# Opening half units joined as doubles of two units, three low weight parts made on TensorE and ScalarE, prologue reordered

## The edit

- The eight half units of each of pairs 0 and 1 become four doubles of two units: each matmul still has 256 columns, but two units fill one PSUM bank of 512, and silu and the product with up run once per double. The second four doubles (d = 4 to 7) belong to pair 1. In the first unit of doubles 0 and 4, all matmuls with xn_hi come first, and those with xn_lo after them.
- The low parts of weight units 2, 3 and 4 are made on TensorE (a float32 matmul with 64 times the identity, a float16 one with minus the identity) and copied to float16 by ScalarE. GpSimd makes 0, 1, 5, 6, 7; VectorE's first is 8, and it makes 12 parts where it made 16.
- TensorE gets 28 matmuls on spare data before the first transposes and 24 after the second.
- ScalarE scales the context by tanh(g_xattn) once per pair, so that the mix is a plain multiply over both halves; the values of a pair are one instruction but for pair 0.
- The prologue of all engines is reordered: the statistics of x for pairs 2 and 3 go behind the first silus, the last step of the first second-layernorm (nm2) moves from GpSimd to VectorE, the second statistics of pair 0 go ahead of the scan of pair 1, and the routing of group 0 goes ahead of the products of doubles 4 to 7.

```diff
-POOL_LOWS = (0, 1, 2, 3, 11, 12, 18, 19)
+
+POOL_LOWS = (0, 1, 5, 6, 7, 11, 12, 18, 19)
+PE_LOWS = (2, 3, 4)
...
+        def low_banks(j):
+            if PE_LOWS.index(j) % 2:
+                return ps_up[:, 2, :], ps_h[:, 0:C]
+            return ps_gate[:, 0, :], ps_gate[:, 1, 0:C]
...
+        def units_of(d):
+            return (d % DOUBLES * 2, d % DOUBLES * 2 + 1) if d < 2 * DOUBLES else (d,)
...
+        def bank_of(ps_bank, d):
+            return ps_bank if d >= 2 * DOUBLES else ps_bank.rearrange("p (u t) -> p u t", u=2)
...
+        def act_weight_low(act, j):
+            act.wait_ge(diff_ready, PE_LOWS.index(j) + 1)
+            gu, down_part = low_banks(j)
+            nc.scalar.copy(w_lo[:, j, 0:GTOK], gu)
+            nc.scalar.copy(w_lo[:, j, GTOK:], down_part).then_inc(wl_act, 1)
+
+        def act_ctx(act, p):
+            act.wait_ge(ctx_loaded[p], 16)
+            v = ctxT[:, :, tokens(p)]
+            nc.scalar.activation(v, v, ACT.Copy, scale=tg[:, 0:1]).then_inc(ctx_ready, 1)
...
+            act.wait_ge(ident_ready, 1)
+            nc.scalar.activation(wide[:], ident[:], ACT.Copy, scale=WSCALE)
+            nc.scalar.activation(minus[:], ident[:], ACT.Copy, scale=-1.0).then_inc(wide_ready, 1)
             act.wait_ge(u_ready, 1)
             nc.scalar.activation(c_in[:], u_used[:], ACT.Exp, scale=-1.0).then_inc(keep_ready, 1)
             act_norm1(act, 0)
-            act_norm1(act, 1)
-            nc.scalar.activation(gate_hi[:], gate_w[:], ACT.Copy, scale=WSCALE).then_inc(gates_ready, 1)
             act.wait_ge(u_ready, 2)
             act_exp(act, 0)
+            act_ctx(act, 0)
+            act_norm1(act, 1)
             act_exp(act, 1)
             for j in range(4):
                 weight_high(act, j)
-            act_stats1(act, ch, 2)
-            act_stats1(act, ch, 3)
-            act_norm1(act, 2)
-            act_norm1(act, 3)
-            act_norm2(act, 0)
-            act_exp(act, 2)
-            act_x_high(act, 0)
+            nc.scalar.activation(gate_hi[:], gate_w[:], ACT.Copy, scale=WSCALE).then_inc(gates_ready, 1)
+            act_weight_low(act, 2)
+            act_ctx(act, 1)
+            act_weight_low(act, 3)
             weight_high(act, 4)
             weight_high(act, 5)
-            act_silu(act, 0, 0)
+            act_weight_low(act, 4)
...
             weight_high(act, 6)
-            act_silu(act, 1, 0)
+            act_silu(act, 0)
             weight_high(act, 7)
-            act_silu(act, 2, 0)
-            act_silu(act, 3, 0)
+            act_silu(act, 1)
+            act_stats1(act, ch, 2)
+            act_silu(act, 2)
+            weight_high(act, 8)
             act_norm2(act, 1)
-            act_silu(act, 4, 0)
+            act_silu(act, 3)
             act_x_high(act, 1)
-            act_silu(act, 5, 0)
-            act_silu(act, 6, 0)
-            act_silu(act, 7, 0)
+            act_norm1(act, 2)
             act_route_exp(act, 0)
+            act_exp(act, 2)
             for m in range(-OPEN, NU):
                 if (g := routed_at(m, 0)) is not None:
...
-                if m == -3:
-                    act_comb(act, 0)
-                if m in (-6, -5):
-                    weight_high(act, OPEN + 6 + m)
...
-                if (unit := projected_at(m)) is not None:
-                    act_silu(act, *unit)
+                if (d := projected_at(m)) is not None:
+                    act_silu(act, d)
+                if m == -6:
+                    act_ctx(act, 2)
+                if m == -4:
+                    act_comb(act, 0)
+                if m == -1:
+                    act_stats1(act, ch, 3)
+                if m == 1:
+                    act_norm1(act, 3)
                 if (n := cast_at(m)) is not None:
                     act_high(act, n)
...
+                if (p := pair_at(m, None, -1, 6)) is not None:
+                    act_ctx(act, p)
...
+        def pool_first_scale2(pool):
+
+            pool.wait_ge(var2_ready, 1)
+            nc.gpsimd.tensor_tensor(rs2[:, 0], ve2[:, 0], halfpow[:].unsqueeze(2), ALU.pow).then_inc(rs2_ready, 1)
...
             pool.wait_ge(sums_ready, 1)
             pool_weight_low(pool, 0)
             pool_weight_low(pool, 1)
+            pool_first_scale2(pool)
+            pool.wait_ge(sums_ready, 3)
+            pool_weight_low(pool, 5)
+            pool_weight_low(pool, 6)
+            pool.wait_ge(x2_ready, 2)
+            pool_weight_low(pool, 7)
+            pool_scale2(pool, ch, 1)
             pool_scale1(pool, ch, 2)
-            pool_scale1(pool, ch, 3)
-            pool_scale2(pool, ch, 0)
-            pool.wait_ge(sums_ready, 3)
-            pool_weight_low(pool, 2)
-            pool_weight_low(pool, 3)
-            pool_scale2(pool, ch, 1)
             for m in range(-OPEN, NU):
+                if m == -1:
+                    pool_scale1(pool, ch, 3)
                 if (p := pair_at(m, None, -7, -5)) is not None and p > 3:
                     pool_scale1(pool, ch, p)
...
+        def dve_first_shift2(dve):
+            dve.wait_ge(rs2_ready, 1)
+            nc.vector.tensor_tensor(nm2[:, 0], less2[:, 0], rs2[:, 0], ALU.mult).then_inc(nm2_ready, 1)
+
...
+        def dve_values(dve, ch, p, halves=slice(0, KH)):
+            dve.wait_ge(ctx_ready, p + 1)
+            dve.wait_ge(F_ready, KH * p + halves.stop)
+            f = F[:, p % 2, halves]
+            ctx_now = ctxT[:, halves, tokens(p)].rearrange("p k (s t) -> p k s t", t=T)
+            ch.link(nc.vector.tensor_tensor(f[:, :, PAIR:, 1:], f[:, :, 0:PAIR, 1:], ctx_now, ALU.mult))
...
+        def dve_mix(dve, ch):
+            num = G[:, :, PAIR:, 0:T]
+            ch.link(nc.vector.tensor_tensor(num, num, G[:, :, 0:PAIR, 0:T], ALU.mult))
...
+        def dve_prod(dve, d):
+            dve.wait_ge(silu_ready, d + 1)
+            dve.wait_ge(up_done, d + 1)
+            h = hidden_of(d)
+            nc.vector.tensor_tensor(h, h, bank_of(ps_up[:, d % 3, :], d), ALU.mult).then_inc(prod_ready, 1)
...
-            for kh in range(KH):
-                dve_values(dve, ch, 0, kh)
-                dve_scan(dve, ch, 0, kh)
+            dve_values(dve, ch, 0, slice(0, 1))
+            dve_scan(dve, ch, 0, 0)
+            dve_values(dve, ch, 0, slice(1, 2))
+            dve_scan(dve, ch, 0, 1)
             dve_sums(dve, ch, 0, 0)
             dve_sums(dve, ch, 0, 1)
             dve_inverse(dve, ch, 0)
             dve_inverse(dve, ch, 1)
-            dve_mix(dve, ch, 0)
-            dve_mix(dve, ch, 1)
+            dve_mix(dve, ch)
             dve_residual(dve, 0)
-            dve_values(dve, ch, 1, 0)
+            dve_values(dve, ch, 1)
+            dve_stats2(dve, ch, 0)
             dve_scan(dve, ch, 1, 0)
-            dve_stats2(dve, ch, 0)
-            dve_values(dve, ch, 1, 1)
+            dve_first_shift2(dve)
             dve_scan(dve, ch, 1, 1)
             dve_sums(dve, ch, 1, 0)
+            dve_x_low(dve, 0)
             dve_sums(dve, ch, 1, 1)
-            dve_inverse(dve, ch, 0, slice(0, 1))
-            dve_x_low(dve, 0)
-            dve_inverse(dve, ch, 0, slice(1, PAIR))
+            dve_inverse(dve, ch, 0)
             dve_inverse(dve, ch, 1)
-            dve_mix(dve, ch, 0)
-            dve_mix(dve, ch, 1)
+            dve_mix(dve, ch)
             dve_residual(dve, 1)
-            dve_prod(dve, 0, 0)
-            dve_weight_low(dve, 4)
+            dve_prod(dve, 0)
             dve_stats2(dve, ch, 1)
-            dve_prod(dve, 1, 0)
-            dve_prod(dve, 2, 0)
-            dve_prod(dve, 3, 0)
-            dve_weight_low(dve, 5)
-            dve_prod(dve, 4, 0)
-            dve_weight_low(dve, 6)
+            dve_prod(dve, 1)
+            dve_prod(dve, 2)
+            dve.wait_ge(gates_ready, 1)
+            nc.vector.scalar_tensor_tensor(gate_lo[:], gate_w[:], WSCALE, gate_hi[:], ALU.mult,
+                                           ALU.subtract).then_inc(gate_split, 1)
+            dve_weight_low(dve, 8)
+            dve_prod(dve, 3)
             dve_x_low(dve, 1)
-            dve_weight_low(dve, 7)
-            dve_prod(dve, 5, 0)
-            dve_prod(dve, 6, 0)
             dve_route_logits(dve, ch, 0)
-            dve_values(dve, ch, 2, 0)
-            dve_values(dve, ch, 2, 1)
-            dve_prod(dve, 7, 0)
-            dve_scan(dve, ch, 2, 0)
             dve_route_weights(dve, ch, 0)
+            dve_route_spread(dve, ch, 0)
             for m in range(-OPEN, NU):
                 if (g := routed_at(m, 0)) is not None:
...
-                if (unit := projected_at(m)) is not None:
-                    dve_prod(dve, *unit)
+                if (d := projected_at(m)) is not None:
+                    dve_prod(dve, d)
                 if m in (-4, -3):
                     dve_h(dve, m + 4)
...
+        def pe_warm(pe, count):
+
+            spare = ident[:].bitcast(F16)
+            for _ in range(count):
+                nc.tensor.matmul(ps_gate[:, 1, 0:PTOK], spare[:, 0:P], spare, start=True, stop=True)
+
```

(223 more changed lines are left out.)

30 lines of the change are left out of this document (7 added, 23 removed).

## The program it belongs to

```python
x_attn = x + tanh(g_xattn) * wkv(time_decay, time_first, k=layernorm(x), v=ctx)   # per channel, over 128 steps
out = x_attn + tanh(g_ffn) * moe(layernorm(x_attn))

# wkv, one step (aa, bb: running sums with weights relative to exp(pp))
y_t = (e1 * aa + e2 * v_t) / (e1 * bb + e2)          # e2 holds exp(u + k_t), the state decays by exp(-exp(decay))

# moe, over all 32 experts
probs = softmax(h @ gate_weight.T); top 8, scaled, cut at TAU = 0.05, renormalised -> combine (tokens x 32)
for w_gu, w_d, c_e in experts:
    g, u = split(h @ w_gu.T)                         # 96 + 96
    acc += (silu(g) * u) @ w_d.T * c_e
```

## Baseline

| what | value |
|---|---|
| median of 3 runs | 425.33 us (425.23 to 425.43) |
| the profiled execution's own time | 425.95 us |
| its span in the trace | 424.1 us |
| TensorE matmul busy | 394.9 us, 93% |
| VectorE busy | 312.1 us, 74% |
| ScalarE busy | 206.7 us, 49% |
| GpSimd busy | 37.1 us, 9% |
| granted TensorE clock, mean | 1.00 |
| TensorE busy in the first 30 us | 7.1 us |

### Its profile

How to read it: one execution, slowest core, us unless ns; L and a number is a source line. 1 busy time by engine, 2 the same in 40 slices (tenths; PEclk the granted TensorE clock), 3 DMA queues, 4 the chain that set the end, 5 groups by cost and what they waited for, 6 DMA issues and landing times.

```text
span 424.1 us, 5642 instructions
## 1 busy us (share of the span) xinstructions
PE 394.9 (93%) x2032; PEld 195.9 (46%) x2032; DVE 312.1 (74%) x566; ACT 206.7 (49%) x403; POOL 37.1 (9%) x60
## 2 busy tenths in 40 slices
PE   2059998998999999999999999999999999999996
PEld 1038853443445444444454444444444444444442
DVE  4998989999857897679566898779647554544555
ACT  5974777575657345435558245443254332233232
POOL 3450003023200000101100000100100000000000
PEclk9999999999999999999999999999999999999999
DMA  7813531236000010000000010000000010000001
GB/s 249 274 67 118 191 111 74 76 108 227 2 2 0 2 49 0 2 0 2 0 1 2 0 51 0 2 0 1 2 0 2 0 49 2 1 2 0 0 2 49
DMA packets 11452, 18.23 MB, mean 43 GB/s; under 512 B 1184, under 2 KB 7328, under 8 KB 11424
## 3 DMA queue, kind: packets, MB, share of 16 engines
q1 hardware_dynamic: 11136, 17.83, 12.5%
q10 hardware_dynamic: 288, 0.04, 0.1%
HBM read 15.77 MB, written 2.10 MB: 42 GB/s over the span
## 4 chain that ended last, share of the span: by engine, by line
PE 80%; DVE 12%; issue 3%; ACT 3%; DMA 1%; POOL 1%; DVEq 0%; POOLq 0%
PE ps_gate L789 26%; PE ps_acc L814 26%; PE ps_up L789 26%; DVE hidden L597 2%; DVE G L537 2%; DVE h_lo L451 2%; DVE G L526 2%; DVE w_lo L589 1%; DMA x_nat<-in_x 1%; DVE G L531 1%; PE ps_h L752 1%; PE ps_h L760 1%; ACT L347 1%; PE ps_h L770 1%; DVE st L494 1%
## 5 line engine op out<-in xcount | busy, mean ns | idle before, releaser
L347 ACT ACTIVATE hidden<-ps_gate 128x512 f32<-128x512 f32 (+1 forms) x104 | 58.5, 563 | 185.2 <-PE ps_gate L789 184.8
L597 DVE TENSOR_TENSOR hidden<-hidden,ps_up 128x512 f32<-128x512 f32 (+1 forms) x104 | 66.8, 645 | 96.7 <-PE ps_up L789 84.6
L789 PE MATMUL ps_gate<-xn_hi,w_hi 128*128 128x512 f16 (+1 forms) x208 | 75.9, 365 | 2.2 <-DVE xn_lo L550 1.6
L789 PE MATMUL ps_up<-xn_hi,w_hi 128*128 128x512 f16 (+1 forms) x208 | 76.0, 365 | 0.0
L789 PE MATMUL ps_up<-xn_lo,w_hi 128*128 128x512 f16 (+1 forms) x208 | 76.0, 365 | 0.0
L789 PE MATMUL ps_up<-xn_hi,w_lo 128*128 128x512 f16 (+1 forms) x208 | 76.0, 365 | 0.0
L789 PE MATMUL ps_gate<-xn_hi,w_lo 128*128 128x512 f16 (+1 forms) x208 | 76.0, 365 | 0.0
L789 PE MATMUL ps_gate<-xn_lo,w_hi 128*128 128x512 f16 (+1 forms) x208 | 76.0, 365 | 0.0
L814 PE MATMUL ps_acc<-h_hi,w_hi 128*128 128x512 f16 x192 | 72.8, 379 | 1.3 <-DVE h_lo L451 1.2
L814 PE MATMUL ps_acc<-h_lo,w_hi 128*128 128x512 f16 x192 | 72.8, 379 | 0.0
L814 PE MATMUL ps_acc<-h_hi,w_lo 128*128 128x512 f16 x192 | 72.8, 379 | 0.0
(11 more groups left out here) (112 smaller groups left out, 353.1 us busy)
## 6 DMA issues: line engine op xcount, KB each, us to landing
w_stage<-in_weights SPq DMA_DIRECT2D x24, 384.0 KB, 3.3
x_nat<-in_x SPq DMA_DIRECT2D x8, 256.0 KB, 4.8
ctxT<-in_ctx SPq DMA_DIRECT2D x8, 256.0 KB, 4.9
xT<-in_xt SPq DMA_DIRECT2D x8, 256.0 KB, 5.4
out_y<-xT SPq DMA_DIRECT2D x8, 256.0 KB, 2.1
gate_w<-in_gate ACTq DMA_DIRECT2D x1, 32.0 KB, 2.8
par<-in_params ACTq DMA_DIRECT2D x1, 4.0 KB, 2.4
```

Source lines behind the costliest of these rows:

```text
L347: nc.scalar.activation(hidden[:, n % HRING, columns(half)], ps_gate[:, e % 2, 0:width(half)], ACT.Silu, scale=GU_UNSCALE).then_inc(silu_re ...
L597: nc.vector.tensor_tensor(h, h, ps_up[:, e % 3, 0:width(half)], ALU.mult).then_inc(prod_ready, 1)
L789: last = nc.tensor.matmul(acc, w[:, j, col], xx[:, kh, tok], start=(kh == 0 and i == 0), stop=(kh == KH - 1 and i == 2))
```

## Timing with the edit

The edit hardly moved the run time (+0.42%).

| | us |
|---|---|
| before, median of 8 | 425.43 (425.19 to 426.19) |
| after the change, median of 8 | 427.64 (426.28 to 428.22) |
| ratio after to before | 1.0042, 95% interval 1.0027 to 1.0057 |
| the profiled execution of after: own time, span | 428.10, 426.3 |

A forecast was written before the change was run, and what follows sets the result against it. It took TensorE as the bound from the first gate matmul at 28.5 us to the end. Start -2.4, speed -2.5, given back +2.2 and later waits -1.0 summed to -3.7 us, thus 421.6 us, range 419.4 to 424.0.

The forecast's parts named there:

- Start: Chain to the first gate matmul: reordered statistics, nm on VectorE, no wait for xn_lo, small savings; 2.4 us earlier.
- Speed: TensorE's opening matmuls: spare matmuls and low parts may have it fast by 26 us, given 60%; likeliest 2.5 us saved.
- Waits near pair 1 and the routing: TensorE waits about 1.2 us at pair 1's normalisation and about 1 us for the routing's table load; 2.2 us given back.
- Later waits: VectorE, full from 80 to 100 us, loses four low parts and smaller work; later waits shrink by perhaps 1 us.
- The strongest way to end slower: Low parts before first normalisation late from late weights, pair 1 and routing waits 3 us or more each, opening slow: 427 us.

## Afterwards

### Why the prediction was wrong

It forecast 421.6 us, 0.9% faster than before: 2.4 us from an earlier start, 2.5 us from a full clock, 2.2 us given back at pair 1 and the routing, and 1 us from shorter later waits; measured were 427.64 us against 425.43 us for the kernel before (ratio 1.0042, 1.0027 to 1.0057), so it went the other way. The main cause is that the change made TensorE wait 3.4 us, near 60 us, for the normalisation of token pair 3, and run at half clock behind that wait.

**Start: right in kind, too large.** It said that the first gate matmul would start 2.4 us earlier, since the second statistics go ahead of a scan, a small step leaves GpSimd, and xn_lo need not be awaited. It started 1.6 us earlier (26.82 for 28.46 us). Of the missing 0.8 us, half a microsecond is ScalarE's copy of the low part of weight unit 4, which ran until 24.42 us, while the shift of the normalisation was ready at 23.9 us. And the key transposes of pair 2, which used to run in idle time ahead of the start, moved behind it, which takes back 0.5 us of the gain.

**Speed: too large.** It gave 60% to a full clock from the first gate matmul, and counted 2.5 us. TensorE was at full clock from 16.4 to 26.7 us, on the spare matmuls and the low parts, and fell to half (1.2 GHz) just as the first gate matmuls began, behind gaps of 1.9 and 0.8 us between 23.5 and 26.8 us; it came back at 30 us. So the gain was 0.9 us (1.6 for 2.5 us of half-clock cost) in the profiled execution; in three others with the same opening that cost was 1.3, 1.6 and 2.8 us. With 26 more spare matmuls in the gaps from 20.3 to 26.6 us the clock stayed up; put into a kernel with the late steps mended, they shortened the profiled span by 1.8 us and the median by 1.1 us. The Trainium skill, "TensorE: Matmul & The Clock Gate", section "HAM oscillation — how this bites in real kernels", describes a clock that falls in a long wait and makes the next stretch start slow. The trace agrees at 61 us, where the half clock behind a wait of 3.4 us cost 1.65 us; in the opening the clock fell as well, although no gap there was over 1.9 us, shorter than the waits that the section tells of.

**Waits near pair 1 and the routing: too large.** Forecast were 1.2 and 1 us given back; TensorE waited 0.7 us at pair 1 and not at all for the routing's transposes.

**Later waits: the step that failed.** The prediction had them shrink by 1 us, because VectorE lost four low parts and smaller work. Instead the waits behind the first gate matmul grew from 2.9 to 5.5 us. VectorE did lose the work (312.1 to 305.2 us busy), from 80 us on it was less full, and a wait of 1.1 us that TensorE had at 104 us was gone in every variant of the changed kernel. What the prediction put at nothing were new waits: the total of a queue says nothing of the order in it. The change also moved steps of the next token pairs from the prologue to just behind the first h (h is silu(gate) times up times the routing weight, what a down matmul needs), and the prediction did not follow these up to who needs them:

- The main cause: the first statistics and normalisation of pair 3, moved from the prologue into the loop. They started at 53.15 us, passed through 2.7 us of small GpSimd steps and a busy ScalarE, and reached TensorE at 60.3 us. TensorE waited 3.4 us, then its clock fell, for another 1.65 us: 5.0 us in a change that ended 2.2 us slower. The same move alone, made in the kernel before, took it from 425.57 to 429.71 us.
- Behind it, hidden by it: both scans of pair 2 and the new context scaling of pair 3 in front of the third h and the silu of unit 8, which the down matmuls that follow need. With the statistics and normalisation of pair 3 moved back early the wait of 3.4 us went, but TensorE waited 2.4 us at 65 us for h_lo, the low part of an h, instead, and the kernel took 426.79 us. With one scan and the context scaling also moved out of the way it took 423.84 us, against 425.41 us for the kernel before. These two steps were not moved while pair 3 was late, so their price beside the first wait is not shown.

The balance of the two profiled executions, one each: -1.6 us of start, -0.9 us of opening clock, +0.5 us of key transposes, +2.6 us of waits (5.5 for 2.9 us), +1.65 us of half clock behind the wait: together +2.25 us, and the spans differ by 2.2 us (426.3 and 424.1 us).

**The strongest way to end slower** was named wrongly too: it put the danger on the weights' late landing ahead of the first normalisation, and on pair 1 and the routing. That its 427 us lies near the measured 427.64 us is luck, since none of this came. The low parts on TensorE were on time to half a microsecond, thanks to the spare matmuls: without them the first gate matmul started 2.8 us later and the kernel took 429.32 us.

Not settled: in its eight executions the kernel lies in two groups, 426.3 to 426.4 us at a mean clock of 0.991, and 427.4 to 428.2 us at 0.984 to 0.988. A fall of the clock that comes in only some of them, or lasts longer in them, could have about this size, but only one of them has a trace. The joining of half units as doubles was not tried alone.

### What to carry to other kernels

When a reordering takes work out of the prologue, write down for each step that moves who needs its result and when, through every small step on other engines and what those have queued in front of it; the sum of an engine's work tells nothing of this. An engine that gets ahead of its old schedule meets the next late input, and one wait can hide a second (here 3.4 and 2.4 us), so take waits away one after the other until the time moves. A wait of the matmul engine can cost twice, itself and the half clock behind it (3.4 and 1.65 us here, though the wait of 2.4 us in another variant was followed by no fall), and spare matmuls into an unused bank saved the second: with the wait filled the profiled span was 1.7 us and the median 1.0 us shorter.

### What the runs showed of the hardware

- The clock fell behind short gaps with some work between them: at 26.7 us after gaps of 1.9 and 0.8 us, though four transposes ran in between. It fell not within the idle time but when work had resumed: 1.00 at 58 to 60 us, four transposes at nearly full pace at 60.35 us, then 0.43 us from one matmul of 512 columns to the next from 60.87 us on.
- The granted clock in the records stands at 1.00 ahead of its first rise, though the matmuls run at half pace: in the kernel before, the first 24 matmuls of 256 columns start 0.213 us apart with 1.00 beside them, and 0.109 us apart from 34 us on. So the first stretch is to be read from the starts.
- Small GpSimd steps vary widely: the three steps of the scale of 128 x 2 values took 0.24, 1.28 and 0.19 us for pair 2 in the changed kernel, and 1.02, 1.21 and 0.29 us for pair 3, while a scan ran on VectorE.
- A float32 matmul of 64 times the identity over 512 columns takes 0.86 us at full clock, as its two matmul records show, and 2.07 us for the first one where TensorE had not been kept busy.
